# A banded attention kernel: the probabilities' mask as a matmul in place of GpSimd's selects

### What does this kernel compute?

```python
# NB = 32 batches of 256 tokens, 128 features, 16 heads of 8, window 128; top 2 of 8 experts, hidden 512
h = layernorm(x) * (1 + ca) + sa
q, k, v = (h @ Wq.T + bq), (h @ Wk.T + bk), (h @ Wv.T + bv)      # split in heads
mask = (j >= i - 128) & (j < i + 128)
scores = where(mask, q @ k.T, 0.0) * 8 ** -0.5                    # a masked score is 0, not minus infinity
x = x + ga * (softmax(scores) @ v)
h = layernorm(x) * (1 + cb) + sb
gate = softmax(h @ w_gate.T); top_scores, top = top_k(gate, 2)
ffn = sum over the 2 chosen experts of top_score * (gelu(h @ W1[e] + b1[e]) @ W2[e] + b2[e])
x = x + gb * ffn
```

### What was edited?

A second mask tile, `neg_keys`, is made in the setup: -1e30 where a key and a query are out of each other's window, for scores with keys on the partitions. Each head's shifted scores get a third matmul, of the bf16 identity with `neg_keys`, so that the exponential gives zero there. GpSimd's two selects on `probs` go, and the values' product waits for the exponentials themselves. In both score tiles only the first matmul has the start flag now. Some integer tiles of the setup move to memory that is used again later.

```diff
--- before
+++ after
@@ -155,6 +155,7 @@
         identb = sb("identb", [P, P], BF16)
         ident_r = sb("ident_r", [P, P], F32R)
         neg = sb("neg", [P, NBLK, P], BF16)
+        neg_keys = sb("neg_keys", [P, NBLK, P], BF16)
         tri = sb("tri", [P, NBLK, P])
         nfloor = sb("nfloor", [P, NBLK])
         row_id = sb("row_id", [P, 1], I32)
@@ -647,6 +647,12 @@
             pool.tensor_scalar(next_row[:, :], expert_id[:, :], float(REGION), None, ALU.mult).then_inc(s_pool0, 1)
             pool.memset(nshift[:, :, :, :, :].bitcast(F32).rearrange("p b k h s -> p (b k h s)"), 0.0).then_inc(s_pool0, 1)
             pool.tensor_copy(ident_r[:, :], ident[:, :]).then_inc(s_pool0, 1)
+            pool.memset(neg_keys[:, :, :], 0.0).then_inc(s_pool0, 1)
+            pool.wait_ge(s_pool0, 36)
+            pool.affine_select(out=neg_keys[:, 0, :], in_=neg_keys[:, 0, :], compare_op=ALU.is_ge, fill=MASKED, base=0,
+                               pattern=[[-1, P]], channel_multiplier=1).then_inc(s_pool0, 1)
+            pool.affine_select(out=neg_keys[:, 1, :], in_=neg_keys[:, 1, :], compare_op=ALU.is_ge, fill=MASKED, base=-1,
+                               pattern=[[1, P]], channel_multiplier=-1).then_inc(s_pool0, 1)
 
             def slot(it, g):
                 G, T, s = BODY * it + g, 2 * it + g // CG, g % CG
@@ -661,15 +667,6 @@
                         e_arg[:, b1, :].rearrange("p (g h k) -> p g h k", h=HG, k=NBLK)[:, (g - 1) % GB, :, :],
                         nshift[:, (g - 1) % 2, :, :, SHIFT].bitcast(F32).rearrange("p k h -> p h k"), 0.0, None,
                         ALU.min).then_inc(s_earg, 1)
-                if live(G - 2, GROUPS):
-
-                    apart(pool, s_exp, HG * (G - 1))
-                    pr = probs[:, g % 2, :, :]
-                    pool.affine_select(out=pr[:, :, P:2 * P], in_=pr[:, :, P:2 * P], compare_op=ALU.is_ge, fill=0.0,
-                                       base=0, pattern=[[0, HG], [-1, P]], channel_multiplier=1).then_inc(s_aff, 1)
-                    pool.affine_select(out=pr[:, :, 2 * P:3 * P], in_=pr[:, :, 2 * P:3 * P], compare_op=ALU.is_ge,
-                                       fill=0.0, base=-1, pattern=[[0, HG], [1, P]],
-                                       channel_multiplier=-1).then_inc(s_aff, 1)
                 if isinstance(it, int) and it == 0 and g == BODY - 1:
                     pool.wait_ge(s_pad, 16 * NE)
                 if g % GB in (1, 2) and live(GB * it + g // GB - 4, NB):
@@ -1384,7 +1381,7 @@
                     after(pe, s_red, HG * G + h - 1)
                     for k in range(NBLK):
                         pe.matmul(pS1[h % 2][:, k * S:(k + 1) * S], q_pack[:, par, s, k * P:(k + 1) * P],
-                                  k_diag[:, par, s, h, :], start=True, stop=False, skip_group_check=True)
+                                  k_diag[:, par, s, h, :], start=(k == 0), stop=False, skip_group_check=True)
 
                     pe.matmul(pS1[h % 2][:, P:P + NBLK * P], identb[:, :], neg[:, :, :].rearrange("p k j -> p (k j)"),
                               start=False, stop=True, skip_group_check=True).then_inc(s_s1, 1)
@@ -1395,8 +1392,10 @@
                         pe.wait_ge(s_qscp, G - 1)
                     after(pe, s_exp, HG * (G - 2) + h - 1)
                     for k in range(NBLK):
-                        last = pe.matmul(pS2[h % 2][:, k * S:(k + 1) * S], k_diag[:, g2 // CG, g2 % CG, h, k * P:(k + 1) * P],
-                                         q_shift[:, g % 2, :], start=True, stop=True)
+                        pe.matmul(pS2[h % 2][:, k * S:(k + 1) * S], k_diag[:, g2 // CG, g2 % CG, h, k * P:(k + 1) * P],
+                                         q_shift[:, g % 2, :], start=(k == 0), stop=False, skip_group_check=True)
+                    last = pe.matmul(pS2[h % 2][:, P:P + NBLK * P], identb[:, :], neg_keys[:, :, :].rearrange("p k j -> p (k j)"),
+                                     start=False, stop=True, skip_group_check=True)
                     last.then_inc(s_s2, 1)
 
                 def weigh_values():
@@ -1410,7 +1409,7 @@
                             pe.wait_ge(s_pos, 2 * (B - 2))
                     if live(G - 3, GROUPS):
                         g3 = (g - 3) % BODY
-                        pe.wait_ge(s_aff, 2 * (G - 2))
+                        pe.wait_ge(s_exp, HG * (G - 2))
                         after(pe, s_ot, G - 3)
                         if g3 % CG == 0:
                             pe.wait_ge(s_vr, 32 * (2 * it + (g - 3) // CG + 1))
```

More of the change, by code:

```diff
@@ L49 @@
 TAB_STEPS = 21
-POOL_SETUP = 35
+POOL_SETUP = 38
 KEY_SLOTS, QUERY_SLOTS = (1, 2, 3, 4), (2, 3, 5, 6)
@@ L200, in build @@
             bias_bits = passing(setup, "bias_bits", [P, 1], I32)
+            step_idi = passing(setup, "step_idi", [P, STEPS], I32)
+            expert_idi = passing(setup, "expert_idi", [P, NE], I32)
+            pad_idi = passing(setup, "pad_idi", [P, NBLK], I32)
             c_in = passing(setup, "c_in", [P, E])
@@ L244, in build @@
         expert_id = sb("expert_id", [P, NE])
-        expert_idi = sb("expert_idi", [P, NE], I32)
         next_row = sb("next_row", [P, NE])
@@ L255, in build @@
         pad_rows = sb("pad_rows", [P, NBLK, ROW])
-        pad_idi = sb("pad_idi", [P, NBLK], I32)
         pad_id = sb("pad_id", [P, NBLK])
@@ L259, in build @@
         ones_row = sb("ones_row", [P, NE])
-        step_idi = sb("step_idi", [P, STEPS], I32)
         step_id = sb("step_id", [P, STEPS])
@@ L330, in build @@
         s_exp = sem("s_exp")
-        s_aff = sem("s_aff")
         s_pv = sem("s_pv")
```

### Where does the old version spend its time?

One profiled execution on the slowest core, in us unless ns is written; L12 is line 12 of the kernel. 1 busy time (PEld: TensorE's weight loads), 2 busy tenths in 40 slices (PEclk: granted clock), 3 DMA queues, 4 the chain that ended last, 5 costly groups with the idle time before them and its releaser, 6 DMA issues. The chain is left out here.

```text
span 1303.2 us, 38798 instructions
## 1 busy us (share of the span) xinstructions
PE 1084.8 (83%) x11911; PEld 882.2 (68%) x12034; DVE 926.3 (71%) x3058; ACT 714.4 (55%) x1779; POOL 676.1 (52%) x1027
## 2 busy tenths in 40 slices
PE   1599999989979979997998999998359999999930
PEld 0477677766767767676776777766249888888820
DVE  6677888968869877896987889777444555555546
ACT  0256666656656656665665666666225555555510
POOL 7013455546545564554564655667724544554543
PEclk9899999989989999998998999999569999999975
DMA  1337433313324132241422423220162222222258
GB/s 37 53 56 200 81 62 78 69 42 64 65 53 87 46 65 49 69 87 41 69 48 58 79 60 69 41 74 28 41 182 70 75 73 79 73 77 73 63 156 253
DMA packets 268804, 99.17 MB, mean 76 GB/s; under 512 B 142720, under 2 KB 263112, under 8 KB 268648
## 3 DMA queue, kind: packets, MB, share of 16 engines
q1 hardware_dynamic: 259944, 79.11, 28.6%
q0 software_dynamic: 8704, 17.97, 4.0%
HBM read 48.55 MB, written 31.70 MB: 62 GB/s over the span
## 5 line engine op out<-in xcount | busy, mean ns | idle before, releaser
L668 POOL TENSOR_SCALAR_AFFINE_SELECT probs<-probs 128x512 f32<-128x512 f32 x128 | 81.4, 636 | 314.0 <-ACT probs L1232 313.9
L746 POOL DMA_INDIRECT y_token<-y_out,dest x144 | 143.8, 999 | 160.2 <-DVE row_gate L1156 80.3
L1010 DVE TENSOR_REDUCE row_max<-pS1b 128x2 f32<-128x512 f32 x256 | 174.4, 681 | 59.6 <-PE pS1b L1389 57.3
L1010 DVE TENSOR_REDUCE row_max<-pS1a 128x2 f32<-128x512 f32 x256 | 175.3, 685 | 48.2 <-PE pS1a L1389 44.9
L1232 ACT ACTIVATE probs<-pS2b 128x512 f32<-128x512 f32 x256 | 154.2, 602 | 81.8 <-PE pS2b L1398 81.6
L1386 PE MATMUL pS1a<-k_diag,q_pack 128*128 128x256 f32 x512 | 130.0, 334 | 40.1 <-issue 27.6
L1232 ACT ACTIVATE probs<-pS2a 128x512 f32<-128x512 f32 x256 | 154.4, 603 | 2.7 <-PE pS2a L1398 2.0
L1551 PEld LDWEIGHTS pO<-w_ring,hidT 128*128 128x128 f32 x1152 | 138.3, 193 | 20.5 <-issue 17.8
L1551 PE MATMUL pO<-w_ring,hidT 128*128 128x128 f32 x1152 | 143.1, 278 | 9.4 <-DVE y_sum L1172 9.3
L684 POOL DMA_INDIRECT x_expert<-h_rows,row_i x128 | 130.0, 1016 | 34.6 <-issue 34.6
L1419 PE MATMUL pO<-probs,v_slot 128*32 128x256 f32 x2048 | 138.7, 389 | 0.0
(11 more groups left out here) (234 smaller groups left out, 2583.7 us busy)
## 6 DMA issues: line engine op xcount, KB each, us to landing
k_diag<-k_pack SPq DMA_DIRECT2D x64, 256.0 KB
xs<-x_expert SPq DMA_DIRECT2D x72, 130.0 KB, 2.2
fin_y<-y_token SPq DMA_DIRECT2D x32, 256.0 KB, 4.0
x_in<-in_L_attn_x_dram SPq DMA_DIRECT2D x16, 256.0 KB, 3.2
v_rows<-xn SPq DMA_DIRECT2D x16, 256.0 KB, 2.3
v_slot<-v_rows SPq DMA_DIRECT2D x32, 128.0 KB, 6.5
x_res<-in_L_attn_x_dram SPq DMA_DIRECT2D x32, 128.0 KB
experts<-in_L_ffn_W_dram SPq DMA_DIRECT2D x16, 256.0 KB, 4.6
```

The costliest lines, as they stand in the source:

```text
L668: pool.affine_select(out=pr[:, :, P:2 * P], in_=pr[:, :, P:2 * P], compare_op=ALU.is_ge, fill=0.0, base=0, pattern=[[0, HG], [-1, P]], cha ...
L746: pool.indirect_dma_start(y_token[:, :], bass.IndirectOffsetOnAxis(ap=dest[:, (u - 1) % SU, k:k + 1], axis=0), y_out[:, (u - 1) % 2, k, :] ...
L1010: dve.tensor_reduce(row_max[:, g % 2, h, :], pS1[h % 2][:, :].rearrange("p (k j) -> p k j", k=NBLK), AX_X, ALU.max).then_inc(s_red, 1)
```

### How fast was the old version?

| | |
|---|---|
| time, median of 3 runs | 1300.9 us (1299.66 to 1304.05) |
| the profiled execution | 1304.94 us, span 1303.2 us |
| mean granted clock of TensorE | 0.94 |
| PE busy, matmuls | 1084.8 us (83%) |
| PEld busy, weight loads | 882.2 us (68%) |
| DVE busy | 926.3 us (71%) |
| ACT busy | 714.4 us (55%) |
| POOL busy | 676.1 us (52%) |

### What happened to the run time?

Change in run time: +1.7%.

The changed kernel takes 1323.95 us (median of 4, 1321.36 to 1327.34) against 1302.47 us for the kernel before in the same comparison: a ratio of 1.0168 with a 95% interval of 1.0136 to 1.0201, so it is 1.7% slower. The profiled execution has a span of 1321.4 us at a mean granted clock of 0.952.

The account below looks back on a forecast made before the run. The prediction took TensorE as attention's busiest engine, VectorE close behind, each waiting for the other in turn; 1300.9 plus 0.4 x 61 = 25 us of unswallowed masks gave about 1326 us, range 1305 to 1352.

Parts of the forecast that it names:

- A mask matmul costs 0.12 us of TensorE's stream: Attention's shifted scores: each added mask matmul takes about 0.12 us of TensorE, 0.48 us a group, 61 us over 128 groups.
- About six tenths of the 61 us are swallowed by waits for VectorE, and 25 us show: Attention on TensorE: about 35 us of waits against 39 us added, 300 to 860 us; 0.4 x 61 = 25 us remains.
- Nothing else moves on TensorE: Attention on TensorE: not stated in the prediction, which counted only the added mask matmuls there and gave loop jumps no term.
- Taking the selects away gives almost nothing: GpSimd in attention: two selects, 0.64 us each per group, are far off the path; removing both gives back almost nothing.
- the way to a faster kernel that the prediction named: GpSimd's normalised rows and residual sum come about 1.3 us earlier per group; masks fully swallowed, about 1290 us; faster 0.10.

### Why the predicted time was right and two of its terms were wrong

A slot is the time from one of the 128 attention groups to the next. They are worked off in eight bodies of 16 groups, and the six in the middle are a loop that jumps back 5 times; the slots that hold these jumps are counted apart.

The main cause of the slowdown is that TensorE carries 512 more matmuls of 0.12 us each on its path: the 122 attention slots without a jump grew from 779.1 to 818.4 us, 39.3 us of the full 512 x 0.12 = 61 us. Without selects and without masks these slots took 774.8 us, so that the masks by themselves cost 43.6 us there, and with every mask issued a second time they took another 43.8 us, and the kernel 1373.05 us. Against this stand 17.7 us that the 5 jumps of the loop gave back, from 61.0 to 43.3 us, because TensorE's code had moved: with it moved further by waits alone, they took 63.7 us again. In the profiled executions 39.3 - 17.7 = 21.6 us, less 3.4 us ahead of the first group and behind the last, make the 18.2 us between the spans of 1303.2 and 1321.4 us; the medians are 21.5 us apart.

- *A mask matmul costs 0.12 us of TensorE's stream, read from the mask that already stood in the unshifted scores.* Right: the new one ends 0.12 us behind its pair (604.24 and 604.36), and a doubled one takes as long again.
- *About six tenths of the 61 us are swallowed by waits for VectorE, and 25 us show.* This is the step that failed: 39.3 us showed, 64%, so that a third was swallowed. The mechanism is there, but its size was off. In the stretch from 300 to 860 us three waits of TensorE for VectorE (the weight loads for the one score tile and for the other, and the shift matmul) took 20.2, 2.9 and 14.9 us before and 6.0, 9.4 and 5.9 us after. They fell by 16.7 us against 39 us of added masks there. The waits were held against the added work of a whole stretch, but they stand in some slots only: two slots in a body, 6.04 us long without masks and selects, are still 6.09 us long with the masks, while others grew by nearly all of the 0.48 us, as from 6.92 to 7.39 us. Two more slots in a body, of 7.96 us before and 7.91 us after, seem to swallow their masks and do not: without selects and masks they take 7.30 us. The masks cost 0.6 us there, and the selects' going paid for it.
- *Nothing else moves on TensorE.* This was silently assumed, and it is the term that was left out, -17.7 us. The pauses were there to be read in the kernel before, 22.0 us from 300 to 860 us, in 8 pauses at 4 jumps. There, TensorE pauses twice at each jump, 3.08 and then 2.68 us, with one matmul between; after, once, 2.99 us. With nothing but 16 instructions of satisfied waits (for a semaphore that has long got there) put ahead of TensorE's loop, the kernel before took 1285.03 us (ratio 0.9885) and its 5 jump slots 44.1 us; its other slots took 779.3 us as against 779.1. With 144 such instructions in the changed kernel the second pause came back, the jump slots took 63.7 us and the kernel 1348.71 us. So what decides on the second pause is neither the selects nor the masks as work, but where the loop's first instructions stand in TensorE's code. At equal placement with one pause, the change costs 1323.95 - 1285.03 = 39 us.
- *Taking the selects away gives almost nothing.* Nearly right: without them, and with no mask in their place, the kernel took 1291.95 us, a gain of 8.5 us or 0.7% (interval 0.4 to 1.0%). 4.3 us came from ordinary slots and 3.6 us from the jump slots. VectorE's 7.0 us of waits for GpSimd's residual sum, the way to a faster kernel that the prediction named, did go, but the slots behind took most of it back.

The predicted 1326 us is 2 us off by luck: a gain that was judged too large (the swallowed masks, by some 14 us) and one that was not seen (the jumps, 17.7 us) stood in for each other.

The order of the pauses points to the loading of code. The Trainium skill says in Runtime: NRT & Kernel Launch, under Instruction fetch mechanics, that an engine's code is streamed in blocks of 16 KiB, 256 instructions, that the next block is loaded while one is executed, and that a taken branch to a target outside what is loaded has to wait for a load. The trace agrees: a queue of the kind instruction moves 99 packets and 1.62 MB before, 16 KB each; each jump has a pause of about 3 us in all kernels; and one such packet moves in the stretch from 595.5 to 599 us, which the second pause fills (transfers of that stretch, by queue: packets, MB, share):

```profile
q8 instruction: 1, 0.02, 1.7%
```

What stays open is why the jump slots are 0.7 us shorter each without the selects, and which part of the swallowed masks was covered by the slack that the selects left.

### What carries over to other kernels?

Price an added instruction by its marginal time in the stream, from ends of neighbours in the timeline, and then go slot by slot: only a slot in which the engine waits for another can swallow it, and a total of waits over a stretch promises too much. Where an engine pauses at a loop's jump for nothing that the profile shows, an edit ahead of the loop can change what the jump costs, by 3 to 4 us each here; before a change of some per cent is judged, look at the first matmuls behind the jump, and compare at the same number of pauses. A few satisfied waits ahead of the loop gave 1.2% here, without any change to the work.

### What did the runs show of the hardware that was not expected?

- Two pauses at a jump, 3.08 and 2.68 us, or one, by 16 instructions of placement: 61.0 against 44.1 us for 5 slots.
- Behind a jump the granted clock can fall to its lower level, 1.2 GHz, for a few us. In the changed kernel it did so behind three of the five jumps (0.81 over the 9 us from the first matmul on, 1.00 behind the other two), and their slots take 8.74 to 9.53 us against 7.86 and 7.81 us. The three stretches below are the changed kernel's, two behind the pause that ends at 609.6 us and one behind that which ends at 721.4 us (columns: stretch, length, busy us of PE, PEld, DVE, ACT, POOL with instructions, granted clock, DMA share, GB/s):

```profile
609.60:611.00 1.40, 1.40 (x12) 1.26 (x13) 0.26 (x1) 0.38 (x1) 0.95 (x4) 1.00 0.06 12
611.00:614.00 3.00, 3.00 (x16) 2.72 (x15) 1.99 (x6) 1.47 (x4) 0.00 (x0) 0.51 0.01 3
...
721.40:724.00 2.60, 2.57 (x21) 2.22 (x21) 1.14 (x4) 1.16 (x4) 1.12 (x4) 1.00 0.03 9
```

Both follow a pause of about 3 us (2.99 and 2.87 us), but the first slot takes 9.37 us and the second 7.81 us. Before, with two pauses, all five jumps lost clock: stretches of 9 us that begin up to 1 us ahead of the body's first matmul had a granted clock of 0.50 to 0.62.

- 288 satisfied waits, 144 instructions of TensorE, moved the first group by 6.2 us (66.1 to 72.3), though TensorE had waited 7.9 us there for the first key tile. In the kernel with every mask twice 48 such instructions stood there, and the first group came 0.6 us later (66.7).
